# Cross attention of four key groups on eight cores: division before the value matmuls instead of after, values as weights in four column groups

## The chip, the cores and the metric

One Trainium2 chip, all 8 cores, the same program on each. Every core computes 2 of the 16 batch entries. The metric is the time of one execution in microseconds on the slowest core; a profiled execution also gives its span, from the first to the last instruction.

## What is computed

The reference, cut (the context's 128 tokens are 77 text, 4 object, 4 others, 43 image tokens; every group has a softmax of its own):

```python
q = _heads(hidden_states @ to_q_w)                     # 128 queries, 20 heads of 16
h_txt = _sdpa(q, _heads(ehs_txt @ to_k_w), _heads(ehs_txt @ to_v_w))
h_obj = _sdpa(q, _heads(ehs_obj @ to_k_object_w), _heads(ehs_obj @ to_v_object_w))
h_oth = _sdpa(q, _heads(ehs_oth @ to_k_others_w), _heads(ehs_oth @ to_v_others_w))
h_ip  = _sdpa(q, _heads(ehs_ip @ to_k_ip_w), _heads(ehs_ip @ to_v_ip_w))
out = _merge(h_txt) + _merge(h_obj) + _merge(h_oth) + _merge(h_ip)
return out @ to_out_w + to_out_b + hidden_states       # x 16x128x320, context 16x128x512, all f32
```

## The kernel before, in words

Everything is f32; one matmul in f32 leaves two records in the trace, a transpose leaves one. Each engine has an instruction list in program order, and semaphores tie the lists together.

TensorE (`@block.tensor`) begins with 44 warm-up matmuls on zeros (L379), then projects the queries (L216), turns them (L225), and projects the keys of the text (L256) and image tokens (L265) and of the small groups (L236, four column groups of 32, one for each 128 of the contraction, summed by L271). From there the 20 heads are five units of four heads (`UNITS`; a unit is two strips of 32 partitions, of two heads (e) each, and two batch entries (b): 8 matmuls). The units of column chunk c = 0 are 0 and 1, of c = 1 are 2 and 3, of c = 2 is unit 4.

For each unit: scores (L292, queries as weights, 32 contraction rows, so the strips of two units run together in four row groups); the maximum over each token group on VectorE (`maxima`, L588 and L590), written into rows that are appended to the queries; a transposition of the queries with the negated maxima (`turn_maxima`, L346) for a chunk, copied out by ScalarE (`maxima_out`, L510); the scores again, now turned, tokens on partitions and the maximum already subtracted (L299); one exponential of 128x1024 by ScalarE (L521). Then the exponentials serve as weights and the values as the moving operand (`value_half`, L358): 40 matmuls with 80 moving columns over 128 weight columns; of the 80, 64 are the four groups' sixteen columns side by side (in `vbd`) and 16 the group indicators, which yield the four softmax sums. `normalise` on VectorE takes the reciprocals of the sums (L597) and multiplies (L599), GpSimd adds the four groups in two steps (`sum_groups`, L686, L690; `last_sum` on VectorE for the last unit), six transposes (`turn_heads`, L368) put the heads on partitions, ScalarE copies them (L556 to L562), and `output` (L372) multiplies by the output weights in 6 matmuls of 320 columns; VectorE adds x and the bias (`result`, L613), which GpSimd had summed (L714). SyncE stores.

The values: four matmuls of 86 tokens x 320 for the image (`values`), four of 77 x 320 for each batch entry's text (`text_values`), all L276, one column group of small values (L236) and their sum (L287). The image values go to their rows of `vbd` by two DMAs (L203). Order and PSUM banks are written out by hand.

Of the kernel before, what the change touches and what calls it, by code (L numbers as in the profile page):

```python
# [28 lines left out]
OW = 80  # L29
# [4 lines left out]
N_WARM = 44  # L34
# [7 lines left out]

UNITS = ((0, 1), (0, 0), (1, 1), (1, 0), (2, 0))
NU = len(UNITS)
SCORED = (1, 0, 3, 2, 4)
# [8 lines left out]
def build(nc, xq_d, xn_d, cc_d, wk_d, wks_d, wv_d, wvs_d, wo_d, bo_d, const_d, krow_d, out_d):  # L54
    ctx = ExitStack()
    with ctx:
# [3 lines left out]
        def sem(name):  # L60
# [17 lines left out]
        sel_v = sb("sel_v", [128, 2 * B * TOK])  # L78
# [3 lines left out]
        g_pad = sb("g_pad", [128, 2, 128])  # L82
        half_of = sb("half_of", [128, 2])
        ind = sb("ind", [128, 2, 128])
# [6 lines left out]
        vip = sb("vip", [B * N_IP, C])  # L91
        vbd = sb("vbd", [128, B, OW // HD, C])

        pT = sb("pT", [128, NU, 2, EB, S])
        rz = sb("rz", [128, NU, B * 4, G])
        og = sb("og", [128, NU, B * 4, G, HD])
        oh = sb("oh", [128, NU, B * 4, 2, HD])
        on = sb("on", [128, B, C])
        oT = sb("oT", [128, NC, B, S])
# [8 lines left out]
        ps_v = ps_o[:, 1, 0:C]  # L108
# [13 lines left out]
            sem(n) for n in ("ident_set", "g_set", "half_set", "sel_cleared", "sel_set", "cleared", "sums_set"))  # L122
        q_done, q_out = [sem(f"q_done{b}") for b in range(B)], [sem(f"q_out{b}") for b in range(B)]
# [3 lines left out]
        vip_done, vip_out, v_in, vt_done, vt_out = (sem(n) for n in ("vip_done", "vip_out", "v_in", "vt_done", "vt_out"))  # L127
        vs_done, vs_out, small_done = sem("vs_done"), sem("vs_out"), sem("small_done")
        small_out = [sem(f"small_out{b}") for b in range(B)]
        s_done, s_max, m_done, m_out, t_done, t_exp_half, t_exp = (  # L130
            sem(n) for n in ("s_done", "s_max", "m_done", "m_out", "t_done", "t_exp_half", "t_exp"))
        pv_done, z_inv, o_norm, o_half, o_sum, o_tail = (
            sem(n) for n in ("pv_done", "z_inv", "o_norm", "o_half", "o_sum", "o_tail"))
# [32 lines left out]
        def heads_at(n, b):  # L166
            bank = (ps_o[:, 0, :], ps_o[:, 1, :], ps_p[:, 1, :])[(n * B + b) % 3]
            return bank[:, 0:4 * OW].rearrange("p (h w) -> p h w", w=OW)

        def scores_at(n):  # L170
            return ps_o if n == 0 else ps_s

        def turned_scores(n):
            return ps_s if n == NU - 1 else ps_t

        def turned_heads(c, b):
            if c == 1:
                return ps_t[:, 0, b * S:(b + 1) * S]
            if c == 0:
                return (ps_s, ps_p)[b][:, 0, 0:S]  # L180
            return (ps_s, ps_o)[b][0:XC[2], 1, 0:S]

        def outputs_of(b):
            return ps_t[:, b, 0:C]

        @block.sync
        def _(sp):
# [8 lines left out]
            for g in (1, 0):  # L196
                sp.dma_start(wv[g][:, :, :], wv_d[g]).then_inc(w_v[g], 16)
            for g in range(2):
                sp.dma_start(wvs[:, g, :, :], wvs_d[g]).then_inc(w_vs[g], 16)
            sp.wait_ge(cleared, 1)  # L200
            sp.wait_ge(vip_out, 1)
            for b in range(B):
                sp.dma_start(vbd[N_TXT:N_BIG, b, 1, :], vip[b * N_IP:(b + 1) * N_IP, :]).then_inc(v_in, 16)  # L203
            sp.dma_start(wo[:, 0:2, :], wo_d[0:256].rearrange("(k p) n -> p k n", p=128)).then_inc(w_o, 16)
            sp.dma_start(wo[0:XC[2], 2, :], wo_d[256:C]).then_inc(w_o, 16)
# [8 lines left out]
        def _(pe):  # L214
# [13 lines left out]
            def turn_groups():  # L228
                for e in range(2):
                    mm = nc.tensor.transpose(ps_p[:, 1, e * 128:(e + 1) * 128], g_pad[:, e, :], ident[:, :])  # L230
                mm.then_inc(turned, 1)
# [42 lines left out]
            def values(keys, w, to, steps=range(KC)):  # L274
                for k in steps:
                    mm = nc.tensor.matmul(to[0:keys.stop - keys.start, 0:C], cT[:, k, keys], w[:, k, :],  # L276
                                          start=(k == 0), stop=(k == KC - 1))
                return mm

            def text_values(b, to, steps=range(KC)):  # L280
                mm = values(slice(b * N_TXT, (b + 1) * N_TXT), wv[0], to, steps)
                if steps[-1] == KC - 1:
                    mm.then_inc(vt_done, 1)

            def small_sums():

                nc.tensor.matmul(ps_v, sel_v[:, :], vs_part[:, :], start=True, stop=True).then_inc(small_done, 1)  # L287
# [47 lines left out]
            def turn_maxima(c):  # L335
                pe.wait_ge(s_max, min(2 * c + 2, NU))
                if c > 0:
                    pe.wait_ge(m_out, c)
                for e in range(2):
                    for b in range(B):  # L340
# [5 lines left out]
                        mm = nc.tensor.transpose(ps_p[:, 0, i * S:(i + 1) * S], columns, ident[:, :])  # L346
                mm.then_inc(m_done, 1)

            def value_half(n, b, j):
                if n == 3 and j == 0:  # L350
                    pe.wait_ge(t_exp_half, 1)
                else:
                    pe.wait_ge(t_exp, n + 1)
                if n * B + b >= 3:
                    pe.wait_ge(o_norm, n * B + b - 2)
                for e in range(2):
                    h = head_of(n, j, e)
                    mm = nc.tensor.matmul(heads_at(n, b)[:, j * 2 + e, :], pT[:, n, j, e * B + b, :],  # L358
# [425 lines left out]
```

## Time and profile before

| | us |
|---|---|
| median of 3 runs (56.25 to 56.96) | 56.31 |
| the profiled execution | 55.76 |
| its span on the slowest core (core 2; the cores have 53.2 to 54.0) | 54.0 |
| TensorE busy, matmul records | 48.5 |
| VectorE busy | 25.7 |
| ScalarE busy | 16.6 |
| GpSimd busy | 13.4 |

The profiled execution is 0.55 us under the median, and 1.76 us of it lie outside the span. TensorE matmuls are pipelined, so its busy time says that something was in the array, not that it was full.

### The profile page before, as it was taken

How to read it: one execution, taken by the hardware profiler on the slowest of the kernel's cores; microseconds unless marked ns; L12 is line 12 of the kernel's file. 1: busy time of each engine (PE TensorE's matmuls, PEld its weight loads, DVE VectorE, ACT ScalarE, POOL GpSimd, SP SyncE). 2: the span in 40 equal slices, each digit the busy share in tenths (PEclk: the TensorE clock that was granted, in tenths of full speed). 3: DMA queues.
4: the chain of work that ended last, by engine and by line, in shares of the span. 5: the costliest groups of instructions: out<-in, count | busy, mean ns of one | idle time of the engine just before them, and what ended most of it. 6: DMA issues, size and time to landing. Idle time of an engine off the chain costs nothing.

```text
span 54.0 us, 1118 instructions; the slowest of 8 cores (53.2 to 54.0 us)
## 1 busy us (share of the span) xinstructions
PE 48.5 (90%) x452; PEld 37.2 (69%) x452; DVE 25.7 (48%) x68; ACT 16.6 (31%) x32; POOL 13.4 (25%) x23
## 2 busy tenths in 40 slices
PE   2999999579999989999999999999999988989900
PEld 2999656359999426675466549999999978765400
DVE  2910050844535960309900729953975355855330
ACT  0270003488000053030153647641641932031200
POOL 6920072048560000000000000006216074980000
PEclk9999999999999999999999999999999999999997
DMA  0499999999999999930488520000000000000033
GB/s 0 114 275 151 248 301 297 269 357 327 336 304 312 307 349 376 379 144 12 71 260 175 152 81 17 6 0 0 12 0 0 0 0 0 0 0 0 0 123 120
DMA packets 3116, 7.93 MB, mean 147 GB/s; under 512 B 466, under 2 KB 1256, under 8 KB 3112
## 3 DMA queue, kind: packets, MB, share of 16 engines
q1 hardware_dynamic: 2888, 7.70, 46.7%
q10 hardware_dynamic: 224, 0.18, 1.7%
q8 instruction: 3, 0.05, 0.4%
q14 instruction: 1, 0.01, 0.0%
HBM read 7.44 MB, written 0.33 MB: 144 GB/s over the span
## 4 chain that ended last, share of the span: by engine, by line
PE 69%; DMA 17%; SPq 3%; DVE 3%; ACT 2%; issue 1%
DMA wk<-in_wk 17%; PE ps_o L358 11%; PE ps_p L276 9%; PE ps_s L292 7%; PE ps_t L372 7%; PE ps_p L358 5%; PE ps_t L256 5%; PE ps_t L265 5%; PE ps_t L276 4%; PE ps_p L346 3%; PE ps_p L236 3%; PE ps_t L299 2%; PE ps_o L236 2%; PE ps_s L225 1%; PE ps_o L271 1%
## 5 line engine op out<-in xcount | busy, mean ns | idle before, releaser
L686 POOL TENSOR_TENSOR oh<-og 128x256 f32<-128x256 f32 x4 | 2.9, 726 | 25.8 <-DVE og L599 25.8
L588 DVE TENSOR_REDUCE q_pad<-ps_s 128x8 f32<-128x616 f32 (+1 forms) x8 | 4.9, 654 | 5.7 <-PE ps_s L292 3.9
L358 PE MATMUL ps_o<-vbd,pT 128*128 128x80 f32 x56 | 7.2, 274 | 0.0
L358 PEld LDWEIGHTS ps_o<-vbd,pT 128*128 128x128 f32 x56 | 6.8, 192 | 0.3
L379 PE MATMUL ps_s<-zeros 128*128 128x128 bf16 x44 | 4.8, 309 | 1.0 <-DVE zeros L621 1.0
L276 PE MATMUL ps_p<-wv,cc 128*86 128x320 f32 (+1 forms) x16 | 5.1, 442 | 0.2 <-ACT ks_part L534 0.2
L379 PEld LDWEIGHTS ps_s<-zeros 128*128 128x128 bf16 x44 | 4.6, 150 | 1.0 <-DVE zeros L621 1.0
L292 PEld LDWEIGHTS ps_s<-kx,qs 32*128 32x128 f32 x64 | 3.9, 186 | 1.5 <-issue 0.9
L292 PE MATMUL ps_s<-kx,qs 32*128 32x128 f32 x64 | 4.6, 283 | 0.0
L299 PE MATMUL ps_t<-qt,kx 32*128 32x128 f32 x64 | 4.6, 283 | 0.0
L708 POOL COPY wkh<-wk 128x256 f32<-128x256 f32 x4 | 3.3, 855 | 4.0 <-DMA wk<-in_wk 4.0
L372 PE MATMUL ps_t<-wo,oT 128*128 128x320 f32 (+1 forms) x12 | 4.0, 452 | 0.1
L256 PE MATMUL ps_t<-cc,wkh 128*128 128x154 f32 x24 | 3.6, 301 | 0.4 <-DVE wkh L619 0.3
L299 PEld LDWEIGHTS ps_t<-qt,kx 32*128 32x128 f32 x64 | 3.9, 186 | 0.1
L216 PE MATMUL ps_o<-xq 128*128 128x320 f32 (+1 forms) x12 | 3.8, 453 | 0.0
L521 ACT ACTIVATE pT<-ps_t 128x1024 f32<-128x1024 f32 x3 | 3.1, 1024 | 2.4 <-PE ps_t L299 2.4
L256 PEld LDWEIGHTS ps_t<-cc,wkh 128*128 128x128 f32 x24 | 3.2, 190 | 0.8 <-DVE wkh L619 0.5
L619 DVE COPY wkh<-wk 128x256 f32<-128x256 f32 x4 | 2.3, 624 | 2.4 <-DMA wk<-in_wk 2.4
L358 PE MATMUL ps_p<-vbd,pT 128*128 128x80 f32 x24 | 3.4, 278 | 0.0
L276 PEld LDWEIGHTS ps_p<-wv,cc 128*86 128x86 f32 (+1 forms) x16 | 2.2, 151 | 1.7 <-DMA wv<-in_wv 0.4
L358 PEld LDWEIGHTS ps_p<-vbd,pT 128*128 128x128 f32 x24 | 3.0, 191 | 0.2
L599 DVE TENSOR_TENSOR og<-ps_o,rz 128x256 f32<-128x256 f32 x7 | 3.0, 425 | 0.2
(88 smaller groups left out, 71.4 us busy)
## 6 DMA issues: line engine op xcount, KB each, us to landing
wks<-in_wks SPq DMA_DIRECT2D x2, 640.0 KB, 11.3
wv<-in_wv SPq DMA_DIRECT2D x2, 640.0 KB, 13.5
wvs<-in_wvs SPq DMA_DIRECT2D x2, 640.0 KB, 15.6
wk<-in_wk SPq DMA_DIRECT2D x2, 384.0 KB, 9.6
xq<-in_xq SPq DMA_DIRECT2D x2, 288.0 KB, 4.0
cc<-in_cc SPq DMA_DIRECT2D x1, 512.0 KB, 7.5
wk<-in_wk SPq DMA_DIRECT2D x2, 256.0 KB, 8.6
wo<-in_wo SPq DMA_DIRECT2D x1, 320.0 KB, 3.2
```

The source lines that it names most:

```text
L216: mm = nc.tensor.matmul(ps_o[:, b, 0:C], xq[k][:, b * S:(b + 1) * S], xq[k][:, T2:T2 + C], start=(k == 0), stop=(k == 1))
L256: nc.tensor.matmul(key_columns(c, 0, N_TXT), k_weights(0, k, c), cT[:, k, 0:B * N_TXT].rearrange("p (b t) -> p b t", b=B), start=(k == 0), ...
L276: mm = nc.tensor.matmul(to[0:keys.stop - keys.start, 0:C], cT[:, k, keys], w[:, k, :], start=(k == 0), stop=(k == KC - 1))
L292: return nc.tensor.matmul(scores_at(n)[:, j, i * S:(i + 1) * S], qs[c][strip_of(n, j), i, :], kx[strip_of(n, j), e, c, b, :], start=True, ...
L299: return nc.tensor.matmul(turned_scores(n)[:, j, i * S:(i + 1) * S], kx[rows, e, c, b, :], qt[c][rows, i, :], start=True, stop=True)
L358: mm = nc.tensor.matmul(heads_at(n, b)[:, j * 2 + e, :], pT[:, n, j, e * B + b, :], vbd[:, b, :, h * HD:(h + 1) * HD], start=True, stop=True)
L372: mm = nc.tensor.matmul(outputs_of(b), oT[0:XC[c], c, b, :], wo[0:XC[c], c, :], start=(c == 1), stop=(c == NC - 1))
L379: nc.tensor.matmul(ps_s[:, 0, 0:128], zeros[:, :], zeros[:, :], start=True, stop=True)
L521: nc.scalar.activation(pT[:, n, :, :, :].rearrange("p j n q -> p (j n q)"), turned_scores(n)[:, :, :].rearrange("p j n -> p (j n)"), ACT.E ...
L588: nc.vector.tensor_reduce(view(q_pad[:, first + g:], (STRIP, 2), (Q_B, EB), (1, 1)), src[:, :, k0:k1], AX_X, ALU.max, negate=True)
L599: nc.vector.tensor_tensor(og[:, n, heads, :, :], heads_at(n, b)[:, :, 0:G * HD].rearrange("p j (g d) -> p j g d", g=G), rz[:, n, heads, :] ...
L708: nc.gpsimd.tensor_copy(to, of).then_inc(wk_last, 1)
```

## The change

- The order is turned round: the sums come first. `sum_groups` on TensorE multiplies indicators (`sum_of`, 32 columns) by the exponentials, 4 strips into 4 column groups, and leaves the sums of all groups of a chunk in one 128x128 block. `invert_sums` (VectorE) takes its reciprocal once per chunk; `spread_inverses` (TensorE, 32 contraction rows) puts the inverses back on the tokens' partitions, and `divide` (VectorE) multiplies the exponentials of a unit, 128x1024, in place.
- `heads_of` and `heads_of_last`: the values are the weights (`v_pad`, 32 columns for each strip, the other head's 16 being zero), the divided exponentials the moving operand with 128 columns, four column groups. The result has the heads on partitions and the groups added, so L358, `normalise`, the two steps of adding on GpSimd, `last_sum` and the six `turn_heads` are gone. Of `output` four matmuls stay, with two for the last chunk on 64 rows each (`output_of_last`).
- The values are packed: 128 text tokens of both batch entries in four matmuls (`values_a`); the other 26 and the 86 image tokens in four column groups, 16 matmuls (`values_b`). SyncE moves them to the tokens' partitions by 4 DMAs (and 2 for the small groups), GpSimd spreads them into `v_pad` by 6 copies.
- New order of scores, turned scores and maxima, new PSUM banks, new order of DMAs (text values ahead of image values, output weights directly behind the inputs, x and bias last), 38 warm-up matmuls for 44, `turn_groups` with 4 transposes for 2.

The diff's core:

```diff
-N_WARM = 44
+N_WARM = 38
+UNITS_OF = ((0, 1), (2, 3), (4,))
+CHUNKS = (2, 1, 0)
-SCORED = (1, 0, 3, 2, 4)
+SCORED = (4, 0, 3, 2, 1)
+TURNED = (4, 2, 3, 0, 1)
+NORMED = (4, 2, 3, 0, 1)
...
         def scores_at(n):
-            return ps_o if n == 0 else ps_s
+            return {4: ps_s, 0: ps_o, 3: ps_s, 2: ps_t, 1: ps_t}[n]
...
+        def sums_at(c):
+            return {2: ps_t, 1: ps_o, 0: ps_p}[c][:, 0, :]
+        def spread_at(n):
+            return {4: ps_t, 2: ps_o, 3: ps_s, 0: ps_o, 1: ps_p}[n]
...
         def _(sp):
+            sp.wait_ge(va_out, 2)
+            sp.dma_start(v_all[0:N_A - N_TXT, 1, :], v_a[N_TXT:N_A, :]).then_inc(v_in[1], 16)
+            sp.wait_ge(vb_out, 1)
+            for b in range(B):
+                sp.dma_start(v_all[N_TXT:N_BIG, b, :], v_b[TOK + b * N_IP:TOK + (b + 1) * N_IP, :]).then_inc(v_in[b], 16)
+            sp.dma_start(v_all[N_A - N_TXT:N_TXT, 1, :], v_b[0:N_LEFT, :]).then_inc(v_in[1], 16)
             sp.wait_ge(cleared, 1)
+            sp.wait_ge(small_out, 1)
+            for b in range(B):
+                sp.dma_start(v_pad[N_BIG:S, b, :, :], v_small[b * TOK:b * TOK + N_SML, :, :]).then_inc(v_small_in[b], 16)
             sp.dma_start(xn[:, :, :], xn_d).then_inc(xn_in, 16)
...
+            def sum_groups(c):
+                for i in range(EB):
+                    for j in range(2):
+                        for n in UNITS_OF[c]:
+                            mm = nc.tensor.matmul(sums_at(c)[strip_of(n, j), 0:S], sum_of[:, i, :], pT[:, n, j, i, :],
+                                                  start=(i == 0), stop=(i == EB - 1))
+                mm.then_inc(z_done, 1)
+            def spread_inverses(c):
+                for i in range(EB):
+                    for j in range(2):
+                        for n in UNITS_OF[c]:
+                            rows = strip_of(n, j)
+                            mm = nc.tensor.matmul(spread_at(n)[:, j, i * S:(i + 1) * S], spread_of[rows, i, :],
+                                                  rz[rows, c, :], start=True, stop=True)
...
+            def heads_of(c, b):
+                for e in range(2):
+                    for strip in range(4):
+                        n, j = UNITS_OF[c][1 - strip // 2], strip % 2
+                        first = (4 * c + strip) * STRIP
+                        mm = nc.tensor.matmul(ps_s[strip * STRIP:(strip + 1) * STRIP, b, 0:S],
+                                              v_pad[:, b, e, first:first + STRIP], pT[:, n, j, e * B + b, :],
+                                              start=(e == 0), stop=(e == 1))
+                mm.then_inc(ot_done, 1)
...
         def _(dve):
+            def invert_sums(c):
+                nc.vector.reciprocal(rz[rows, c, :], sums_at(c)[rows, 0:S]).then_inc(z_inv, 1)
+            def divide(n):
+                nc.vector.tensor_tensor(flat, flat, spread_at(n)[:, :, :].rearrange("p j n -> p (j n)"),
+                                        ALU.mult).then_inc(p_norm, 1)
...
+            for n in SCORED[:4]:
                 maxima(n)
+            for to, of in in_slots(v_small, ps_p[0:B * TOK, 1, 0:C]):
+                copied = nc.vector.tensor_copy(to, of)
+            copied.then_inc(small_out, 1)
+            maxima(1)
+            invert_sums(2)
+            invert_sums(1)
+            divide(4)
+            divide(2)
+            invert_sums(0)
+            divide(3)
+            divide(0)
+            divide(1)
```

TensorE's list in the changed kernel from `ks_out` on, in short form (what each call waits for stands behind it):

```python
small_keys()                 # ks_out
values_a(range(1))           # w_v[0]
scores_of_both(4, 0)         # qs_out, kx_out
values_a(range(1, KC))
turn_maxima(2)               # maxima(4)
scores_of_both(3, 2)
small_part(g, wvs)           # va_out, w_vs; both g
values_b(range(KC))          # w_v[1], maxima_out(2)
small_sums()                 # vs_out
turn_maxima(1)               # maxima(2), the fourth
scores_and_turned(1, 4)
turned_both(2, 3)            # maxima_out(1), vb_out, small_out
turn_maxima(0)               # maxima(1), exponentials(4)
sum_groups(2)
turned_both(0, 1)            # exponentials(2), maxima_out(0)
sum_groups(1)                # exponentials(3)
spread_inverses(2)           # invert_sums(2)
spread_inverses(1)           # invert_sums(1), exponentials(0)
sum_groups(0)                # exponentials(1)
heads_of_last()              # divide(4), v_spread, v_small_in
output_of_last()             # w_o, copy of its heads
spread_inverses(0)           # invert_sums(0), divide(2)
heads_of(1, b)               # divide(3); b = 0, 1
output(1, b)                 # copy of these heads
heads_of(0, b)               # divide(1)
output(0, b)
```

ScalarE's list after `turned_out(2)`: two copies of text values, `maxima_out(2)`, small values, `v_b`, `maxima_out(1)`, `exponentials(4)`, `exponentials(2)`, `maxima_out(0)`, `exponentials(3)`, `(0)`, `(1)`, then five copies of heads.

## Rows read from the trace of the kernel before

**Rows 1.** The page: busy time of TensorE; its granted clock in 40 slices.

```profile
PE 48.5 (90%) x452; PEld 37.2 (69%) x452; DVE 25.7 (48%) x68; ACT 16.6 (31%) x32; POOL 13.4 (25%) x23
...
PEclk9999999999999999999999999999999999999997
```

**Rows 2.** The chain that ended last, 0 to 20 us: start, length, what.

```profile
2.58 8.97 DMA wk<-in_wk
...
20.12 0.14 issue
```

**Rows 3.** Timeline of TensorE matmuls, 20 to 36 us: start, length, instructions.

```profile
20.26 1.28 PE L276 MATMUL ps_p<-wv,cc 128*86 128x320 f32 x4 [0.21 <-ACT ks_part L534]
21.38 0.74 PE L271 MATMUL ps_o<-const,ks_part 128*128 128x16 f32 x6
...
23.18 0.38 PE L292 MATMUL ps_s<-kx,qs 32*128 32x128 f32 x2
...
23.39 0.28 PE L292 MATMUL ps_s<-kx,qs 32*128 32x128 f32 x2
...
24.28 2.38 PE L276 MATMUL ps_t<-wv,cc 128*77 128x320 f32 x8
...
27.06 0.66 PE L346 MATMUL ps_p<-ident,q_pad 128*128 128x128 f32 x4
27.64 1.28 PE L236 MATMUL ps_o<-wvs,cS 128*32 128x320 f32 x16
28.86 0.38 PE L292 MATMUL ps_s<-kx,qs 32*128 32x128 f32 x2
...
31.64 0.70 PE L287 MATMUL ps_o<-vs_part,sel_v 128*128 128x320 f32 x2
...
34.90 0.65 PE L346 MATMUL ps_p<-ident,q_pad 128*128 128x128 f32 x4
35.40 0.57 PE L358 MATMUL ps_o<-vbd,pT 128*128 128x80 f32 x4
```

**Rows 4.** Windows of 0.1 us, line 236 alone: matmuls, then weight loads, busy (count).

```profile
27.60:27.70 0.10, 0.06 (x4) 0.06 (x8) 1.00 1.46 333
...
28.20:28.30 0.10, 0.10 (x8) 0.09 (x4) 1.00 0.42 64
```

**Rows 5.** Groups by line and shape: busy us, mean ns of one.

```profile
L358 PE MATMUL ps_o<-vbd,pT 128*128 128x80 f32 x56 | 7.2, 274 | 0.0
...
L521 ACT ACTIVATE pT<-ps_t 128x1024 f32<-128x1024 f32 x3 | 3.1, 1024 | 2.4 <-PE ps_t L299 2.4
...
L599 DVE TENSOR_TENSOR og<-ps_o,rz 128x256 f32<-128x256 f32 x7 | 3.0, 425 | 0.2
...
L597 DVE RECIPROCAL rz<-ps_o 128x16 f32<-128x16 f32 x7 | 1.8, 254 | 2.1 <-PE ps_o L358 2.1
...
L697 POOL COPY vbd<-const 128x320 f32<-128x320 f32 x2 | 1.0, 526 | 4.1 <-DMA const<-in_const 4.1
...
L613 DVE TENSOR_TENSOR res<-ps_t,xb 128x320 f32<-128x320 f32 x2 | 1.0, 492 | 1.4 <-PE ps_t L372 1.3
...
L559 ACT ACTIVATE oT<-ps_s 128x128 f32<-128x128 f32 x1 | 0.3, 278 | 2.5 <-PE ps_s L368 2.5
```

**Rows 6.** Timeline of VectorE: start, length, instructions.

```profile
22.15 0.44 DVE L577 SCALAR_TENSOR_TENSOR kx<-ps_o,half_of,ind 128x48 f32<-128x48 f32 x2 [2.40 <-PE ps_o L271]
24.39 1.22 DVE L588 TENSOR_REDUCE q_pad<-ps_s 128x8 f32<-128x616 f32 x2 [1.79 <-PE ps_o L292]
...
25.66 1.21 DVE L588 TENSOR_REDUCE q_pad<-ps_o 128x8 f32<-128x616 f32 x2
...
50.72 1.03 DVE L613 TENSOR_TENSOR res<-ps_t,xb 128x320 f32<-128x320 f32 x2 [1.32 <-PE ps_t L372]
```

**Rows 7.** SyncE's queue, the transfer of x for the result; then its landing.

```profile
26.30 0.58 SPq L206 DMA_DIRECT2D xn<-in_xn  x1
...
DMA to landing us min/median/max: 7.0/7.0/7.0
```

More of the change, by code:

```diff
@@ L28 @@
 NC = 3
-OW = 80
 TOK = 32
@@ new lines, in spread_inverses @@
+            def spread_inverses(c):
+                for i in range(EB):
+                    for j in range(2):
[3 more added lines that the diff above has]
+                                                  rz[rows, c, :], start=True, stop=True)
+                            if i == EB - 1 and j == 1:
+                                mm.then_inc(z_spread, 1)
@@ new lines, in heads_of_last @@
+            def heads_of_last():
+                for e in range(2):
+                    for b in range(B):
+                        for j in range(2):
+                            rows = slice(b * 64 + j * STRIP, b * 64 + (j + 1) * STRIP)
+                            first = (8 + j) * STRIP
+                            mm = nc.tensor.matmul(ps_p[rows, 1, 0:S], v_pad[:, b, e, first:first + STRIP],
+                                                  pT[:, NU - 1, j, e * B + b, :], start=(e == 0), stop=(e == 1))
+                mm.then_inc(ot_done, 1)
@@ L371, in output, with output_of_last @@
+            def output_of_last():
+                for b in range(B):
+                    rows = slice(b * 64, b * 64 + XC[2])
+                    nc.tensor.matmul(outputs_of(b), oT2[rows, :], wo[rows, 2, :], start=True, stop=False)
             def output(c, b):
-                mm = nc.tensor.matmul(outputs_of(b), oT[0:XC[c], c, b, :], wo[0:XC[c], c, :],
-                                      start=(c == 1), stop=(c == NC - 1))
-                if c == NC - 1:
+                mm = nc.tensor.matmul(outputs_of(b), oT[:, c, b, :], wo[:, c, :], start=False, stop=(c == 0))
+                if c == 0:
@@ L476, in _ @@
-            pe.wait_ge(o_tail, 2)
-            turn_heads(2, 1)
+                output(1, b)
+            pe.wait_ge(p_norm, 5)
+            for b in range(B):
+                heads_of(0, b)
             for b in range(B):
                 pe.wait_ge(ot_out, 4 + b)
-                output(2, b)
+                output(0, b)
         @block.scalar
@@ L708, in _ @@
                     nc.gpsimd.tensor_copy(to, of).then_inc(wk_last, 1)
-            for n in range(NU - 1):
-                sum_groups(n)
+            pool.wait_ge(cleared, 1)
+            pool.wait_ge(va_out, 2)
+            for b in range(B):
+                pool.wait_ge(v_in[b], 16 * (1 + 2 * b))
+                for to, of in in_slots(v_pad[0:N_BIG, b, :, :], v_all[0:N_BIG, b, :]):
+                    copied = nc.gpsimd.tensor_copy(to, of)
+                copied.then_inc(v_spread[b], 1)
             pool.wait_ge(xn_in, 16)
```

324 lines of the change are left out of this document (124 added, 200 removed).

## The prediction

> **What bounds the kernel now.** I read first the page's busy times with the granted clock, then the chain that ended last, then the timelines of TensorE and VectorE. The page [rows 1] shows TensorE with matmuls in the array for 90% of the span, all at the full granted clock (2.4 GHz level) until the last slice, VectorE at 48% and ScalarE at 31%. In the chain [rows 2] the reader is to see a hinge: up to 11.6 us the end is set by the transfers of the key weights (8.97 us), from there on by TensorE, with a last outside wait of 0.14 us at 20.12, for ScalarE's copy of the small keys. What the change does ahead of 20 us lies in front of that transfer or beside it, so all that counts is TensorE's list from 20.12 to the last output at about 51.1 and what can hold it up. The timeline [rows 3] gives the prices of this list: it hardly waits, so work that is taken out is time, as long as no other engine steps into its place.
>
> **Prices.** From start to next start in [rows 3]: a value matmul of 320 columns 0.56 us (20.26 to 21.38 are two); small keys 0.58 (21.38 to 21.96); eight matmuls of 320 columns in four column groups 1.22 (27.64 to 28.86), so 0.61 for four together against 0.56 for one alone: column groups run side by side; a score group (16 matmuls of 128 columns in four row groups) 1.10 (23.18 to 24.28), of which the first round of four takes 0.21 (23.18 to 23.39) and the seven others with the way out 0.89; four transposes 0.50 (34.90 to 35.40); sum of small values 0.6. A record of L358 takes (0.57 - 0.27) / 3 = 0.10 to 0.11 us.
> VectorE: the maxima of one unit 1.27 us (24.39 to 25.66), the last of them done 1.35 after its start; small keys out 0.44 [rows 6]. A multiply of 256 elements takes 0.425 and an addition of 320 0.492 [rows 5], both from PSUM, 1.05 ns an element more: `divide` with 1024 elements comes to 0.425 + 768 x 1.05 ns = 1.23 us. ScalarE: an exponential 1.02, a copy of 128 columns 0.28 [rows 5]. Handing over from one engine to the next costs about 0.05 us.
>
> **What no row shows.** (a) The reciprocal of 128 elements. Of 16 it takes 0.254 [rows 5], where a multiply's line gives 0.425 - 240 x 1.05 ns = 0.17; if the whole excess belongs to the elements, one costs 1.05 + 5 = 6 ns, and 128 come to 0.254 + 112 x 6 ns = 0.95; if it is fixed, to 0.37. I take 1.0 us, because a fixed excess has no cause in these rows, and keep 0.37 to 1.2.
> The Trainium skill ("VectorE: DVE Perf Modes", First, the fixed hardware budget) says that the reciprocal is an iterative divide with a repeat count of 8. Eight cycles an element would make it, by an estimate from that page, 1.2 us and the end 0.2 us later than my value; the 6 ns that the row allows at most lie under it.
> (b) `sum_groups` and `heads_of`: full contraction, 32 weight columns, four column groups, but 128 moving columns instead of the 320 of L236. Upper side: groups whose weight loads are not hidden. In the windows of L236 [rows 4] the four loads of a round lie within about 0.1 us, beside matmuls of 0.28 a round; with 128 columns a round streams for 0.107, just as long. So a round costs between 0.107 (hidden, as in the score group) and 0.21 (load, then stream). I take the score group's price for its like: `sum_groups` 1.10 (8 rounds), `spread_inverses` 1.10 (the same form as L292), heads of one chunk and batch entry 4 rounds = 0.43, with 0.20 once for the change of form (first round of the score group).
> (c) `output_of_last`, two matmuls on 64 rows each: 0.60 if side by side, 1.16 if one after the other. I take 0.60, as row groups do run together [rows 3].
>
> **The sum, along the engines.** Times of the span.
> 1. To the first scores. Small keys 20.16 to 20.74, one value matmul (the transfer of the first value weights is the one that was there at 20.2, of the same size), and VectorE has the keys out at 21.4: scores start at 21.45 where they started at 23.18. That is 1.7 us of the gain; the four image-value matmuls that stood there are one text-value matmul now.
> 2. Scores(4, 0) 1.10, three value matmuls 1.67, transposes 0.50, scores(3, 2) 1.10, small values 1.22, `values_b` 4 x 0.61 = 2.45, sum 0.58, transposes 0.50, scores and turned (1, 4) 1.10: 31.67. The values together cost 4.7 us where twelve matmuls cost 6.7. VectorE: maxima 4 and 0 from 22.7 to 25.3, 3 and 2 from 25.95 to 28.6; the transposes that need them stand at 24.2 and 30.1, so they wait for nothing. Values' copies on ScalarE are over at 25.2 and 30.2, before 25.8 and 31.7.
> 3. Turned (2, 3) to 32.77. Maxima(1) runs 31.80 to 33.15 and holds TensorE up for 0.43. Then transposes 0.50, sum(2) 1.10, turned (0, 1) 1.10, sum(1) 1.10, spread(2) 1.10: 38.1. The reciprocals run 34.95 to 35.95 and 37.15 to 38.15; the second costs a wait of 0.1. Spread(1) 1.10, sum(0) 1.10: 40.4. ScalarE's five exponentials end at 38.0, in time.
> 4. VectorE behind it in order: divide(4) 38.2, divide(2) 39.4, reciprocal(0) 40.6, divide(3) 41.5 to 42.7. TensorE: heads of the last chunk 40.4 to 41.0, copy by ScalarE (wait 0.55), output 0.60, spread(0) 1.10 to 43.3, which wanted the reciprocal at 41.6. Divide(0) and (1) on VectorE 43.4 to 45.8; under them TensorE does heads and outputs of chunk 1 to 45.6, and waits 0.2.
> 5. Heads(0) 45.83 to 46.9, copy, outputs 2 x 0.58 to 48.2, end of the last addition 48.87.
> Before, it ended at 50.72 + 1.03 = 51.75 [rows 6]. Change: -2.9 us; what follows, the store, stays. So the span is 54.0 - 2.9 = 51.1, the profiled execution 55.76 - 2.9 = 52.9, and the median, 0.55 above it, 53.4.
> By kinds: values -2.0; L358 80 records x 0.107 = -8.5 with six transposes -0.7 and a saving of 0.6 on outputs; new +6.6 for sums and spreads and +2.8 for heads; the rest is waits. TensorE keeps some 1.7 us of waits, now on VectorE.
>
> **What I cost at nothing, and its cover.** Fewer warm-ups, the two transposes more and the wider copy of indicators: all over before the key weights land at 11.55; if they didn't hide, +0.3. The values' way into `v_pad`: SyncE waits for `vb_out` (30.2), four transfers, GpSimd 6 copies of 64 to 128 elements, under 0.53 us for 320 each batch entry [rows 5], together about 1.7 with their strides; ready at about 36, needed at 40.4, cover 4.4. Behind these waits in SyncE's queue stand x and bias: issued at about 33.4 instead of 26.3; at the same 7.0 us to landing [rows 7] they are there at 41.4, GpSimd's sum at 43.2, needed at 47.8, cover 4.6. The output weights go ahead of them and have more room than before.
>
> **Spread of the sum.** Reciprocal at 0.37: -0.1 only, as the waits take it; at 1.2: +0.2. Sums at 0.95, spreads at 1.0 and divide at 1.15 with it: -1.0 in all. Divide at 1.5: +0.55. Output of the last one after the other: +0.56. Handing over at 0.10: +0.7. Sums at 1.35 and heads at 0.55 a chunk: +1.0. Several of these at once: +1.9. So 51.9 to 55.5 belongs to the forecast's mechanism, most of it between 52.4 and 55.3.
>
> **Rivals.**
> - *The weight loads of the column groups are not hidden* (slower). Place: the three `sum_groups` and the five groups of heads, some 38 rounds on the path. At 0.21 a round instead of 0.107, sums are 1.9 and heads 0.86, and every later step of the chain moves: +4.1, 53.4 + 4.1 = 57.5, slower. At 0.175 a round it is +2.55, 56.0, no change. It turns to slower than before from 0.183 a round on. For it: no row has four loads within 0.107. Against it: score groups load four strips of 128 columns in that time. 0.14.
> - *VectorE takes over.* From 38 us on it has two reciprocals' remainder, five divisions and both additions in a row, and the last two divisions have nothing of weight beside them. If a division from PSUM to where it came from costs 1.8 us and each handing over 0.1: 5 x 0.57, of which three to four count, +1.8, with the handing over +2.5: 55.9. Against it: the line through 256 and 320 elements is straight. 0.10.
> - *The cover of x fails.* With a landing 14 us after the issue instead of 7.0, behind the values' small packets, it is +2.3: 55.7. It decides from 11.6 us on. 0.04.
> - *Quicker still.* Column groups hide all, handing over is shorter, the last output runs beside the spread: -1.0 and below, 52.4 to 51.5. 0.12.
> Forecast as written: 0.60.
> The Trainium skill ("TensorEngine Tiling (Array Packing)", Key Properties) says that changing the tiling mode drains TensorE, which speaks against a list that changes form a dozen times. The trace has it as the first round of a score group, 0.21 against 0.11 [rows 3]. I counted it once a group; counted at the way out too, 13 changes would add about 1 us, which stays within the range.
>
> **How the numbers follow.** 53.4, between 52.1 and 56.0: this leaves out the full price of the first rival and the far ends of the others. Two per cent of 56.31 is 1.1 us, about what a measurement tells from no change. Faster by over that is under 55.2: the forecast almost wholly, the quick rival, a little of the others, 0.73; within it 0.15; slower, over 57.4, 0.12.
>
> **What would show it.** Scores starting at 21.5; `sum_groups` 1.1 us from start to next start (1.9 if the loads show); the reciprocal of 128 elements at 1.0; `divide` at 1.23; a wait of TensorE at about 32.8 for the maxima and one of half a microsecond around 41; the last addition ending at 48.9. The prediction is wrong if a round of column groups takes over 0.18 us, or if TensorE waits for VectorE for over 3 us between 32 and 48.

## The result: 3.4% faster, where 5% was forecast

The changed kernel takes 54.66 us (median of 4 runs, 54.42 to 55.52), the kernel before, run beside it, 56.36 us (56.25 to 56.96). The ratio is 0.966 with an interval of 0.957 to 0.975: faster, by 1.9 us where 2.9 were forecast. Executions in which one die's cores ran over 1% longer than the other's, or that took over 1.5% longer than the fastest of their kernel, are left out of the ratios and of the times given for a kernel below; of the changed kernel that is the profiled one, 55.52 us, and the three that remain took 54.72, 54.60 and 54.42 us.

The page of the profiled execution, slowest core; it answers to [rows 1]. TensorE's share fell from 90% to 84% at the same clock, and its matmul and weight-load records grew from 452 + 452 to 618 + 618.

```profile
span 52.8 us, 1424 instructions; the slowest of 8 cores (50.8 to 52.8 us)
...
PE 44.3 (84%) x618; PEld 32.4 (61%) x618; DVE 26.5 (50%) x54; ACT 15.6 (30%) x29; POOL 9.1 (17%) x22
...
PEclk9999999999999999999999999999999999999997
```

The cores of that execution, which lasted 55.52 us: span and mean granted clock.

```profile
core 1: 51.3 us, clock 1.000
...
core 3: 50.8 us, clock 0.996
core 4: 52.6 us, clock 0.987
core 5: 51.3 us, clock 0.997
core 6: 52.7 us, clock 1.000
core 7: 52.8 us, clock 0.993
```

The reader is to see two families: five cores at 50.8 to 51.3, three at 52.6 to 52.8. Before, all eight lay within 0.8 us. Core 3, whose small keys are copied out at 20.05 us (20.11 on the slowest core of the kernel before), can be laid straight on the forecast. Its TensorE, start and length, to be read against [rows 3]:

```profile
20.80 0.79 PE L311 MATMUL ps_p<-wv,cc 128*128 128x320 f32 x2
21.57 0.38 PE L335 MATMUL ps_s<-kx,qs 32*128 32x128 f32 x2
...
27.13 0.43 PE L318 MATMUL ps_p<-wv,cc 128*26 128x320 f32 x1
...
29.40 0.75 PE L330 MATMUL ps_p<-vs_part,sel_v 128*64 128x320 f32 x2
...
33.28 0.66 PE L386 MATMUL ps_s<-ident,q_pad 128*128 128x128 f32 x4 [0.55 <-DVE q_pad L633]
...
35.97 1.08 PE L393 MATMUL ps_o<-pT,sum_of 128*32 128x128 f32 x32
36.98 1.16 PE L402 MATMUL ps_t<-rz,spread_of 32*128 32x128 f32 x16
...
40.13 0.62 PE L423 MATMUL ps_p<-pT,v_pad 128*32 128x128 f32 x16
41.25 0.81 PE L430 MATMUL ps_t<-wo,oT 64*128 64x320 f32 x4 [0.50 <-ACT oT L602]
...
43.09 1.08 PE L412 MATMUL ps_s<-pT,v_pad 128*32 128x128 f32 x32
44.13 1.34 PE L433 MATMUL ps_t<-wo,oT 128*128 128x320 f32 x4
```

And its VectorE, which answers to [rows 6]:

```profile
34.99 0.95 DVE L640 RECIPROCAL rz<-ps_t 64x128 f32<-64x128 f32 x1 [1.76 <-PE ps_t L393]
...
38.19 1.22 DVE L645 TENSOR_TENSOR pT<-pT,ps_t 128x1024 f32<-128x1024 f32 x1
...
44.35 1.21 DVE L645 TENSOR_TENSOR pT<-pT,ps_p 128x1024 f32<-128x1024 f32 x1
47.50 1.03 DVE L651 TENSOR_TENSOR res<-ps_t,xb 128x320 f32<-128x320 f32 x2 [1.94 <-PE ps_t L433]
```

The last addition ends at 48.53, forecast 48.87. I call "the part" what lies between the copy of the small keys and the last addition. Before it is 31.64 us; here 28.48 on five cores (-3.16, forecast -2.88), 28.66 on core 2, and 30.2 and 30.1 on cores 7 and 6. So the forecast's own sum held. In the profiled execution the gain was lost in three other places.

**A stop of TensorE on cores 6 and 7.** TensorE of core 7: it stands for 1.54 us in the middle of one group of matmuls, with nothing to wait for ("issue" is not a semaphore).

```profile
39.49 0.42 PE L393 MATMUL ps_p<-pT,sum_of 128*32 128x128 f32 x8
41.45 0.86 PE L393 MATMUL ps_p<-pT,sum_of 128*32 128x128 f32 x24 [1.54 <-issue]
```

**A slow store on core 4.** DMA of the stretch 48 to 53 us, on core 3 and then on core 4; the last line is the store, with the us from issue to landing.

```profile
q1 hardware_dynamic: 288, 0.33, 18.0%
issues: line engine op xcount, KB each, median us to landing
out<-res SPq DMA_DIRECT2D x2, 160.0 KB, 1.9
```

```profile
GB/s 0 0 0 0 0 184 469 338 287 174 338 338 338 123 0 0 0 0 0 0 10 10 10 10 10 20 31 20 20 21 0 0 0 0 0 0 0 0 0 0
DMA packets 289, 0.34 MB, mean 69 GB/s; under 512 B 32, under 2 KB 288, under 8 KB 288
...
q1 hardware_dynamic: 288, 0.33, 18.5%
q8 instruction: 1, 0.02, 2.2%
issues: line engine op xcount, KB each, median us to landing
out<-res SPq DMA_DIRECT2D x2, 160.0 KB, 3.0
```

One packet of another queue, of kind "instruction", is among the store's 288; a thin tail of some 10 to 30 GB/s follows, and from the store's issue to the core's end it takes 4.8 us (47.80 to 52.6), where core 7 takes 2.8 (50.02 to 52.8).

**Time outside the span.** It is 2.72 us (55.52 - 52.8), where it was 1.76. On core 7 the same kind of packet arrives in the window 54 to 56 us, after the core's last instruction:

```profile
DMA packets 1, 0.02 MB, mean 8 GB/s; under 512 B 0, under 2 KB 0, under 8 KB 0
## 3 DMA queue, kind: packets, MB, share of 16 engines
q8 instruction: 1, 0.02, 3.5%
```

No trace was kept of the three executions that the ratio rests on. Their slowest cores took 52.9, 51.6 and 51.7 us, so 1.8, 3.0 and 2.7 us lay outside the span: two of the three lost mostly there, the third on one slow core. That the causes seen in the profiled execution are theirs too is likely, and not shown.

All three places have this queue in common. Its packets are 16 KB and take 0.9 to 2.0 us. The kernel before has three on each core, the last starting at 37 to 40 us; the changed one has four or five. The DMA of cores 3 and 7 shows where the third one falls. On core 3 it comes between 36 and 38 us:

```profile
q1 hardware_dynamic: 226, 0.31, 42.8%
q8 instruction: 1, 0.02, 3.2%
```

On core 7 the window 36 to 38 us has none, and the DMA engines are busier with the other queue; the packet comes in the window 39 to 40, just ahead of the stop:

```profile
q1 hardware_dynamic: 202, 0.35, 83.2%
```

```profile
q1 hardware_dynamic: 41, 0.03, 30.0%
q8 instruction: 1, 0.02, 5.7%
```

The reading, which the experiments test: the packets bring TensorE's instructions. Its matmul and weight-load records, 904 before, have become 1236, so the stream got longer and fetches more often; a packet that is late stops the engine.

### The profile page after: what moved, and what is told of

Its sections match the earlier page's. It is cut to its first block, busy times and chain, and to the rows that moved or that the text cites. A ratio compares the mean times of both kernels' runs of the same rounds, so it can differ in the third digit from the quotient of the medians.

```text
span 52.8 us, 1424 instructions; the slowest of 8 cores (50.8 to 52.8 us)
## 1 busy us (share of the span) xinstructions
PE 44.3 (84%) x618; PEld 32.4 (61%) x618; DVE 26.5 (50%) x54; ACT 15.6 (30%) x29; POOL 9.1 (17%) x22
## 3 DMA queue, kind: packets, MB, share of 16 engines
q1 hardware_dynamic: 3093, 7.92, 51.9%
## 4 chain that ended last, share of the span: by engine, by line
PE 59%; DMA 17%; DVE 7%; issue 6%; SPq 3%; ACT 2%
DMA wk<-in_wk 17%; PE ps_t L291 5%; PE ps_t L300 5%; PE ps_p L271 5%; PE ps_p L311 5%; PE ps_s L335 4%; PE ps_o L402 4%; PE ps_p L318 4%; PE ps_t L433 2%; DVE pT L645 2%; DVE q_pad L631 2%; PE ps_p L393 2%; PE ps_t L335 2%; PE ps_s L342 2%; PE ps_t L402 2%
## 5 line engine op out<-in xcount | busy, mean ns | idle before, releaser
L291 PEld LDWEIGHTS ps_t<-cc,wkh 128*128 128x128 f32 x24 | 3.2, 190 | 2.0 <-issue 1.2
L631 DVE TENSOR_REDUCE q_pad<-ps_s 128x8 f32<-128x616 f32 (+1 forms) x4 | 2.4, 654 | 2.1 <-PE ps_o L335 1.3
L612 DVE SCALAR_TENSOR_TENSOR kx<-ps_t,half_of,spread_of 128x240 f32<-128x240 f32 x6 | 2.3, 459 | 2.1 <-PE ps_t L300 2.1
L556 ACT ACTIVATE wkh<-wk 128x256 f32<-128x256 f32 x4 | 2.5, 661 | 2.6 <-DMA wk<-in_wk 2.6
L631 DVE TENSOR_REDUCE q_pad<-ps_t 128x8 f32<-128x616 f32 (+1 forms) x4 | 2.4, 651 | 1.0 <-PE ps_t L335 1.0
L645 DVE TENSOR_TENSOR pT<-pT,ps_o 128x1024 f32<-128x1024 f32 x2 | 2.4, 1222 | 0.8 <-PE ps_p L402 0.8
L300 PE MATMUL ps_t<-cc,wkh 128*128 128x96 f32 x24 | 2.8, 274 | 0.0
L300 PEld LDWEIGHTS ps_t<-cc,wkh 128*128 128x128 f32 x24 | 2.8, 192 | 0.0
L433 PE MATMUL ps_t<-wo,oT 128*128 128x320 f32 x8 | 2.7, 458 | 0.0
L311 PE MATMUL ps_p<-wv,cc 128*128 128x320 f32 x8 | 2.7, 456 | 0.0
L566 ACT ACTIVATE pT<-ps_s 128x1024 f32<-128x1024 f32 x2 | 2.1, 1026 | 1.1 <-PE ps_p L342 0.6
```

What stands on the lines that cost most here:

```text
L291: nc.tensor.matmul(key_columns(c, 0, N_TXT), k_weights(0, k, c), cT[:, k, 0:B * N_TXT].rearrange("p (b t) -> p b t", b=B), start=(k == 0), ...
L300: mm = nc.tensor.matmul(key_columns(c, N_TXT, WIDE), k_weights(1, k, c), keys, start=(k == 0), stop=(k == KC - 1))
L311: mm = nc.tensor.matmul(ps_p[:, 1, 0:C], cT[:, k, 0:N_A], wv[0][:, k, :], start=(k == 0), stop=(k == KC - 1))
L433: mm = nc.tensor.matmul(outputs_of(b), oT[:, c, b, :], wo[:, c, :], start=False, stop=(c == 0))
L631: nc.vector.tensor_reduce(view(q_pad[:, first + g:], (STRIP, 2), (Q_B, EB), (1, 1)), src[:, :, k0:k1], AX_X, ALU.max, negate=True)
L645: nc.vector.tensor_tensor(flat, flat, spread_at(n)[:, :, :].rearrange("p j n -> p (j n)"), ALU.mult).then_inc(p_norm, 1)
```

## The experiments

The expectations speak of other causes, too, since this one was formed while the runs were made. Stops are given as the time from one matmul's start to the next, which on core 7 above makes 1.81 us, where 0.11 is usual. A "third packet" is the third of that kind on a core, placed by how many TensorE records had started when it began (from the trace's start times; these are all 1257 records of the engine, 21 more than its matmuls and weight loads).

**The changed kernel again.**

> The changed kernel once more, as the control of the three beside it. In its first profile the part from the small keys' copy to the last addition took 28.5 us on six cores and 30.1 to 30.2 on two, against 31.6 before; on those two TensorE stood still for 1.5 us inside a group of sums, behind a late packet of its instruction stream. Theory: this stop falls on other cores and in other numbers from run to run, and the stretch before the copy is later than before by 0.5 us. Rival: both belong to that one execution. Expected 54.6 us; median core 51.0, one or two cores at 52.6 in some executions.

It took 54.95 us, slowest span 52.6, 2.35 outside. The profile is of an execution of 57.61 us, whose cores 2 and 3 had a mean granted clock of 0.87 and 0.86; two others stopped in the sums, for 0.55 and 0.60 us, and their third packets came at record 865. On the other six they came at 699 to 853; one of these, at 853, has a shorter gap of 0.43 us at the same place. As expected, the stops fall on other cores. One core's store took 2.8 us, with a packet at 50.0, 1.0 us behind the issue.

**x and bias early.**

```diff
             (wo loads)
+            sp.dma_start(xn[:, :, :], xn_d).then_inc(xn_in, 16)
+            sp.dma_start(bias[:, :], bo_d.partition_broadcast(128)).then_inc(bias_in, 16)
             sp.wait_ge(va_out, 2)
...
-            sp.dma_start(xn[:, :, :], xn_d).then_inc(xn_in, 16)
-            sp.dma_start(bias[:, :], bo_d.partition_broadcast(128)).then_inc(bias_in, 16)
```

> x and bias are loaded directly behind the output weights instead of last. Theory of the late load: the transfers of x and bias at 34 to 38 us hold up the third packet of TensorE's instruction stream, so without them no core stops (28.5 us on all eight) and the time falls by 0.5 to 1 us. Rival: the packet is late by itself, and the stops stay on some of the cores. Rival two: the added transfers at the front delay the keys, and the time rises by up to 0.5.

55.32 us (55.28 to 55.63), ratio 0.973 (0.965 to 0.981): the 0.5 to 1 us that was expected isn't there. No stop in the sums on any core, as expected, and the third packet at records 766 to 778 on all eight. But now the weight loads for the small values wait 0.5 to 1.6 us for their transfer near 26 us, on all eight cores, the part is 28.6 to 29.7, and one core has a slow store (2.9). That x makes this transfer late is likely and not shown: in two later runs, with x twice at the end and in the best version, where x comes behind it, six cores of eight wait 0.5 to 1.0 us there.

**Output weights late.** The `wo` loads stand behind `v_all<-v_a`.

> The output weights are loaded behind the first transfer of text values (26 us) instead of directly behind the inputs. Theory: their transfers and their issue at 9 to 15 us delay the key weights and the small ones by 0.5 us; the copy of the small keys then ends at 19.7 on the mean of the cores instead of 20.2, and the time falls by 0.5. Rival: the 0.5 is the spread of landings from one execution to the next, and nothing moves.

55.03 us, from a single execution. In the profile the small keys come at 20.2 us on the mean, no earlier than the 20.2 of the change: nothing shows that the output weights delay them. The end of the early part at 20.2 instead of 19.7 is within what one kernel shows by itself, since the kernel before gave 20.1 when it ran again. Stops of 0.60 and 2.23 us on two cores, third packets at records 865 and 955, and a gap of 0.53 us on a third, at 861.

**Output weights, x and bias all in the middle**, behind `v_all<-v_a`, at about 26 us.

> Output weights, x and bias all at 26 us, as before the change. If both theories hold: copy of the small keys at 19.7, no stop of TensorE, 53.3 us. If neither: 54.6. If only the first: 54.1, if only the second: 54.0.

54.15 us, from a single execution, slowest span 51.9, 2.25 outside; 54.1 was expected if the first theory alone holds. No stop; third packet at 695 to 806; the part 28.48 to 28.68 on seven cores. On the eighth it is 29.71: the values land later.

**The kernel before again, and with 38 warm-ups** (`N_WARM = 38`).

> The kernel before, once more, for its profile on the chip of this call. In its first profile the copy of the small keys ended at 19.7 us on the mean of the eight cores; in five profiles of the changed kernel and its variants at 20.2 to 20.4. Theory: something in the change makes the key weights land 0.5 us later, and this profile shows 19.7 again. Rival: landings differ from chip to chip and run to run, and it shows up to 20.4.

> The kernel before with 38 warm-up matmuls for 44, alone of the change. Theory: nothing but the first query projection moves, to 5.0 us where the queries have landed; the key weights still decide, and the time is that of before. Rival: fewer warm-ups are what moves the small keys' copy from 19.7 to 20.2 or leave TensorE at the lower clock for a while.

56.31 and 56.95 us, the part at 31.6 on most cores of both. Six warm-ups less move only the start of the query projection, from 5.7 to 5.0 us; cost 0, as forecast.

**Fewer instructions: 18 warm-ups of 512 columns for 38 of 128**, which takes 40 records out of the stream (the tile of zeros grows with it).

```diff
-            for _ in range(N_WARM):
-                nc.tensor.matmul(ps_s[:, 0, 0:128], zeros[:, :], zeros[:, :], start=True, stop=True)
+            for _ in range(18):
+                nc.tensor.matmul(ps_s[:, 0, :], zeros[:, 0:128], zeros[:, :], start=True, stop=True)
```

> The changed kernel with 18 warm-up matmuls of 512 columns for 38 of 128: the same stretch of warm-up, 40 records less in TensorE's instruction stream. The kernel before has 1.8 us outside the slowest core's span in every run; the changed one has 1.8 to 3.0, and some of its cores load a fifth packet of instructions at the very end (TensorE's record 1257 of 1257). Theory: its stream reaches just past a packet's end, the last few instructions wait for a packet, and the shorter stream has 1.8 us outside the span in every run and no such packet: 0.5 to 1 us faster, 53.8. Rival: the packet at the end is not waited for, and nothing changes, 54.6. The stops in the middle stay, as x and bias are still loaded late.

54.73 us (54.66 to 55.16), 0.969 (0.958 to 0.980), where 53.8 was expected. A packet behind the end remains on one core of eight, where none was expected, and 1.8, 1.8 and 2.2 us lie outside the span. No core stops, though x is still late, where the stops were expected to stay; the part is 28.48 on seven of eight. A shorter stream would explain it, but this run can't show that: the warm-ups took 6 us instead of 4, the small keys came 1.0 us later, and so the third packets, at much the same time of 37.4 to 39.2 us, met TensorE at an earlier record, 782 to 835. The lateness of the keys also takes back what the missing stops gave.

**The middle order, with the last chunk's output behind the spread of the inverses.**

```diff
-            pe.wait_ge(w_o, 64)
             pe.wait_ge(ot_out, 1)
-            output_of_last()
             pe.wait_ge(z_inv, 3)
...
             spread_inverses(0)
+            pe.wait_ge(w_o, 64)
+            output_of_last()
```

> Output weights, x and bias at 26 us, and the output matmuls of the last chunk behind the spreading of the last inverses instead of ahead of it. TensorE then starts the spreading when the reciprocal is there (41.97 us in the first profile's core 1) instead of at 42.6, and VectorE divides without a pause: the part from the small keys' copy to the end falls from 28.5 to 27.8 us. Rival: the copy of the last chunk's heads, which the spreading must wait for as it writes the same bank, or the outputs themselves take the gain back: 28.5.

53.80 and 53.22 us, no ratio. The part is 28.57 on three cores, where 27.8 was expected: nothing gained, the output only moved to between the spread and the next heads. But on cores 2, 3, 6 and 7 it is 29.5 to 29.9, and this is the prediction's "cover 4.4" failing. TensorE and GpSimd of core 2:

```profile
41.10 0.64 PE L423 MATMUL ps_p<-pT,v_pad 128*32 128x128 f32 x16 [1.55 <-POOL v_pad L739]
```

```profile
37.68 0.71 POOL L739 COPY v_pad<-v_all 120x128 f32<-120x128 f32 x3 [22.90 <-DMA v_all<-v_b]
40.13 0.71 POOL L739 COPY v_pad<-v_all 120x128 f32<-120x128 f32 x3 [1.75 <-DMA v_all<-v_b]
```

In all four executions 1.8 us lie outside the span; the last packets are here at 45.3 to 47.5, ahead of the store.

**x and bias in the middle, alone.**

```diff
             sp.dma_start(v_all[0:N_A - N_TXT, 1, :], v_a[N_TXT:N_A, :]).then_inc(v_in[1], 16)
+            sp.dma_start(xn[:, :, :], xn_d).then_inc(xn_in, 16)
+            sp.dma_start(bias[:, :], bo_d.partition_broadcast(128)).then_inc(bias_in, 16)
             sp.wait_ge(vb_out, 1)
```

> The changed kernel with x and bias at 26 us, that alone. Theory of the late load: the third instruction packet comes at record 700 to 780 on all cores, no stop inside the sums, values' transfers as before (35.5 and 38 us), 28.5 us in the part on all cores; 54.1 us. Rival: x's and the bias's transfers reach into those of the values and make them late, as the output weights and x together did on five of eight cores: some cores at 29.5.

54.32 us (54.08 to 54.85), 0.965 (0.959 to 0.971). No stop, third packet at 695 to 778. Yet the ratio is no lower than the 0.966 of the changed kernel, though here only 1.8 us lie outside the span in every execution. In the profile (54.98 us) two cores have a store of 2.9 us, with packets 1.0 and 1.6 us behind its issue, and a third, the slowest, got its small keys only at 22.43.

**x twice at the end.**

```diff
             sp.dma_start(xn[:, :, :], xn_d).then_inc(xn_in, 16)
+            sp.dma_start(xn2[:, :, :], xn_d).then_inc(xn2_in, 16)
```

> The changed kernel, x loaded twice in its late place (the second time into a buffer that nothing reads). Theory of the late load: the third instruction packet comes later still, at record 900 or more on most cores, and TensorE stops for 1 to 3 us inside the sums on at least four of eight; x plus bias at 45, just in time. Rival, packets late by themselves: records 700 to 930 as in the changed kernel, stops on two cores at most.

55.41 us. Stops of 0.70 to 1.57 us on four cores of eight, with third packets at 869 to 903. Four cores were expected, but packets at 900 or more on most: on the other four they come at 695 to 842, and the next run, with x once, has them as late (695 to 955) and three such stops with two short ones. So the doubling shows no effect of its own. TensorE of core 5, at the same place in the stream as core 7 of the change:

```profile
40.30 0.43 PE L397 MATMUL ps_p<-pT,sum_of 128*32 128x128 f32 x8
42.01 0.86 PE L397 MATMUL ps_p<-pT,sum_of 128*32 128x128 f32 x24 [1.29 <-issue]
```

**Copies in place of the reciprocals**; this kernel leaves out the inversion of the sums.

```diff
-                nc.vector.reciprocal(rz[rows, c, :], sums_at(c)[rows, 0:S]).then_inc(z_inv, 1)
+                nc.vector.tensor_copy(rz[rows, c, :], sums_at(c)[rows, 0:S]).then_inc(z_inv, 1)
```

> The changed kernel with a copy in the place of each reciprocal (it leaves out the division by the sums, the multiplications stay): 0.3 us instead of 0.95 each. The forecast held that the three reciprocals cost the end 0.1 us, as other waits cover them: 28.4 instead of 28.5 us on cores without a stop. Rival: VectorE sets the end, and two of three reciprocals count: 27.2.

54.97 us, with three stops of 1.39 to 2.73 us and two gaps of 0.47. A copy takes 0.28 us instead of 0.95, and the part is 28.20 on the three cores that nothing else held, forecast 28.4: 2.0 us less work on VectorE are worth 0.28. VectorE is not the bound.

**The best version found**: x and bias in the middle, `sum_groups(0)` ahead of `spread_inverses(1)`, its reciprocal ahead of `divide(2)`.

```diff
             spread_inverses(2)
-            pe.wait_ge(z_inv, 2)
-            pe.wait_ge(t_exp, 4)
-            spread_inverses(1)
             pe.wait_ge(t_exp, 5)
             sum_groups(0)
+            pe.wait_ge(z_inv, 2)
+            spread_inverses(1)
...
             divide(4)
-            divide(2)
             invert_sums(0)
+            divide(2)
```

> x and bias behind the first transfer of text values (26 us), the output weights early as in the changed kernel; the sums of the last chunk ahead of the spreading of the middle one, and their reciprocal ahead of the second division. The reciprocal is then there at 40.4 instead of 42.0 and the spreading of the last inverses waits for the outputs of the last heads alone: 28.1 to 28.3 us from the small keys' copy to the last addition against 28.5. With x away from 34 to 38 us no stop of TensorE, and a time 1.8 us over the slowest span: 53.5 us, 0.94 to 0.95 of the kernel before. Rival: the values' small transfers land after 40 us on some cores, as they did with the output weights at 26 us, and hold the last heads: 54.2.

53.38 us (53.17 to 53.52, 4 executions) against 56.4, ratio 0.945 (0.940 to 0.950): better than both kernels. In the profile cores of 50.6 to 51.7, no stop and no slow store; 1.77 to 1.83 us outside the span in four of all six executions, 2.1 and 2.9 in the others. But the part is not under 28.3: it is 28.55 on two cores and 28.7 to 29.1 on the six whose weight loads wait 0.5 to 1.0 us for the small values' weights (core 3: 28.92). TensorE and VectorE of core 3 say why the new order brings nothing: the reciprocal is over at 40.07, 1.4 us earlier, yet the spread of chunk 0 stands behind the last chunk's output, and that behind ScalarE's copy.

```profile
41.11 0.81 PE L430 MATMUL ps_t<-wo,oT 64*128 64x320 f32 x4 [0.49 <-ACT oT L601]
41.85 0.37 PE L402 MATMUL ps_o<-rz,spread_of 32*128 32x128 f32 x1
```

```profile
39.12 0.95 DVE L639 RECIPROCAL rz<-ps_p 128x128 f32<-128x128 f32 x1
...
43.08 1.22 DVE L644 TENSOR_TENSOR pT<-pT,ps_o 128x1024 f32<-128x1024 f32 x1 [0.62 <-PE ps_p L402]
```

So the reordering of sums brought nothing to the part. What sets this kernel apart from the one with x in the middle alone is its slowest core, 51.2 to 51.7 us in the four executions where that has 52.3 to 53.1; in that one's profile the slow cores are those of the two slow stores and the late keys. Whether the new order has a share in this is open.

**The three effects over all profiles** (14 executions of 8 cores):

- Stops. With x and bias late and the full stream (40 cores) the third packet comes at records 691 to 955. TensorE stops for 0.55 to 2.7 us on all 13 cores where it came at 865 or later, for 0.25 to 0.53 us on six of the nine where it came at 846 to 861, and on none before. On all of these 19 cores the stop stands ahead of the same matmul record, the 471st of 618, and it ends 1.2 to 1.5 us after the packet's end: the later the packet, the longer the stop. With x in the middle or early (40 cores) the packet comes at 695 to 806, and no core stops.
- Stores. 5 cores of 112 have a store of 2.8 to 3.0 us, 107 have 1.8 or 1.9. On these five a packet starts 1.0 to 1.6 us behind the store's issue; on no other core does one.
- Outside the span. The time is the later of two ends: slowest span + 1.8 us, or end of the last packet of any core - 0.25 us. Both constants are fitted to these executions.

```
                   time   slowest span   last packet ends   the rule gives
before             55.76      54.0            40.96             55.8
after              55.52      52.8            55.76             55.5
x early            55.32      53.5            54.74             55.3
wo late            56.72      54.6            56.96             56.7
all in the middle  54.15      51.9            54.40             54.2
wide warm-ups      54.66      52.5            54.90             54.7
output moved       53.80      52.0            48.58             53.8
best               53.52      51.7            48.86             53.5
x in the middle    54.98      53.2            54.25             55.0
x twice            55.41      53.4            55.46             55.2
no division        54.97      53.2            54.56             55.0
```

The same holds for the other three, within 0.05 us; with x twice the rule is off by 0.2. That the third packet is late because of x and the bias is shown by experiment in one direction: with them away from 34 to 38 us it is never late, in five runs. Doubling x did not make it later. That a late packet causes the stop rests on the fixed place and the fixed lag above. For the store and for the time outside, the traces show that they coincide; no run moved a last packet alone.

## Why the prediction was right, and where a term was off

- *The list from 20 us on.* Right. From the copy to the first scores 1.52 us, forecast 1.34. `values_b` with its way out 2.27 (27.13 to 29.40), forecast 2.45. `sum_groups` 1.01 (35.97 to 36.98), forecast 1.10. Spread 1.1. Two batch entries of heads 1.04, forecast 1.06 with the change of form. The wait for the maxima 0.55, forecast 0.43; the one near 41 us 0.50, forecast 0.55. `output_of_last` 0.75 to 0.81, forecast 0.60: two matmuls on 64 rows do run together, but not quite for the price of one. None of these is off by more than 0.21, and the part by 0.3 to the good side.
- *The unknown prices.* `divide` 1.22 where the line through shorter instructions gave 1.23. The reciprocal of 128 elements 0.95, the upper end of what the row of 16 elements allowed ((0.95 - 0.254) / 112 = 6.2 ns an element more). The page "VectorE: DVE Perf Modes" of the Trainium skill (First, the fixed hardware budget) led to an estimate of 1.2 us; the trace, with 0.95, doesn't agree. The effect of its size was under-rated: 0.67 us less for each is worth 0.28 in the part, where I had -0.1 for about as much.
- *Column groups.* A round of four costs 0.13 us with everything (8 rounds, 1.01 to 1.04), far under the 0.183 at which the change would have become slower: the four weight loads are hidden. "TensorEngine Tiling (Array Packing)" of the Trainium skill (Key Properties) has a drain at each change of mode; with some 0.15 us above 8 x 0.107 in each group the trace allows one, and it is in the terms.
- *VectorE takes over* did not happen (the copies in place of reciprocals), nor did *the cover of x fails*: x and bias are summed by 40.7 to 42.9 us, needed at 47.5.
- *What failed*: "what follows, the store, stays. So the span is 54.0 - 2.9 = 51.1, the profiled execution 55.76 - 2.9 = 52.9". The sum for an undisturbed core was carried over to the slowest core and to the time outside it. Over the executions that are compared (23 of the kernel before, four of the changed one) the mean core fell from 54.1 to 51.2 (-2.9), the slowest from 54.7 to 52.2 (-2.5), and the time from 56.5 to 54.7 (-1.9), as the time outside grew from 1.8 to 2.5. In the profiled execution: without the stops and the slow store the slowest core would be core 1 or 5 with 51.3, and with 1.8 outside 53.1, where 52.9 was forecast; it took 55.52. Moving x and bias behind the values was costed by its cover alone, and not by what else travels on the DMA engines at 34 to 38 us; the longer list was costed by its time in the array, and not as a stream that has to be fetched. That the measured time still lies between 52.1 and 56.0 is in part luck: the range was made for prices of matmuls, divisions and transfers, and what used it up was none of them.
- *A cover mis-sized.* "Ready at about 36, needed at 40.4, cover 4.4." The three transfers of `v_b` were issued at 30.0 to 32.1 on core 3 and land 5 to 6 us later; I had taken some 2 us. GpSimd there:

```profile
35.14 0.71 POOL L739 COPY v_pad<-v_all 120x128 f32<-120x128 f32 x3 [19.66 <-DMA v_all<-v_b]
37.70 0.71 POOL L739 COPY v_pad<-v_all 120x128 f32<-120x128 f32 x3 [1.85 <-DMA v_all<-v_b]
```

It is ready at 38.4, needed at 40.1: cover 1.7. It held in the change and was gone on some cores when the output weights and x went ahead (1.55 us of wait, above).

## What to carry to other kernels

A change that trades few wide matmuls for many small ones lengthens the instruction list: look at the instruction packets on the DMA queues, at how many there are and what else travels when the next is due, and keep bulk transfers away from there. Look also where the last one falls; here it coincided with slow stores and late ends. A sum along one core's engines gives the undisturbed core; the time is that of the slowest of eight plus what lies outside its span, so each needs a term of its own. A transfer that nothing waited for has no price in the profile; take it from a like transfer's issue and landing before calling its cover safe.

## What the runs showed of the hardware

- TensorE's list seems to arrive during the execution in packets of 16 KB, about 1 us each; behind a bulk transfer it can be late enough to stop the engine in the middle of a group for 0.25 to 2.7 us, until 1.2 to 1.5 us after the packet's end. That the packets are TensorE's is inferred from their count and from the stops, which always stand ahead of the same record.
- A packet that falls among the packets of a 320 KB store coincides with 1.1 us more until landing and 1.8 to 2.0 us more to the core's end; one behind a core's end with a later end of the execution (2.7 us outside the span for 1.8).
- Warm-up matmuls of 512 columns took 0.32 to 0.36 us each, 18 of them about 6 us, while the granted clock is shown as full.
- Transfers between places in SBUF of 33 to 54 KB in rows of 1280 bytes took 5 to 6 us from issue to the copy that waits for them, with or without x behind them.
